# Two edits around the expert loop of a two-layer transformer block: where the first raw layer 1 weights are loaded, and how many expert row loads stand ahead of the first row gather

## The chip, the cores and the metric

The kernel runs on one core of one Trainium2 chip. The metric is the device time of one execution in microseconds. The times shown are the median of 3 runs, 1384.66 us (1382.70 to 1385.36), and one profiled execution, from which every row below is taken.

## The reference

Input x has 8 batches of 256 positions with 256 channels (2048 tokens). Two residual layers are computed in fp32:

```
x = x + lightning_attention_0(layernorm(x))      16 heads of 16, decay by head
x = x + moe(layernorm(x))                        64 experts, top 8 of a softmax, FFN 96, capacity 512 rows an expert
x = x + lightning_attention_1(layernorm(x))      16 heads of 128, RMS norm, sigmoid gate
x = x + silu_gated_ffn(layernorm(x))             hidden 1024
```

In the mixture of experts a token's row goes to the buffers of its eight experts; each expert multiplies its 512 rows by a gate and an up matrix, then by a down matrix; the token's result is the sum of its eight result rows, each times its softmax weight.

## The kernel before

The tensor y_rows in device memory holds 512 rows for each of the 64 experts. Layer 0 (up to about 230 us) scatters normalized token rows into it. Then comes the expert stage (to about 585 us), and after it layer 1, in four steps of two batches each.

**Precision.** Every large product is made of three matmuls on pairs of a high and a low part: ScalarE writes the high part (a rounding copy), VectorE the low part (value minus high part). For weights of layer 1 this is `high_part(n)` and `low_split(n)`: they read the tile `raw` (two places) and write the tile `ring` (five places).

**The expert stage.** Each engine runs its own program, in order; semaphores join them.
- GpSimd: `load_rows(e, s)` (L622) waits until TensorE has transposed the rows of expert e-2 (semaphore b_x_ps), then issues the 512 KB load of expert e's rows from y_rows into `xg[s]`, two places in turn.
- TensorE: `b_trans(e+1)` (L866, 8 transposes), `b_hidden(e)` (L878, 12 matmuls), `b_out(e-1)` (L891, 12 matmuls), expert after expert. `b_trans(e)` waits for the rows of e and for the low part of the rows of e-1.
- ScalarE and VectorE: high and low parts of the rows (L1295, L1739) and of the expert's weights, SiLU and product of the hidden values, copies of the results (L1177, L1770).
- SyncE: `expert_step(e)` loads the weights of expert e+4 and stores the result rows of e-1 over its rows in y_rows (`store_expert`, L463), each store behind its two result copies.
- The last eleven experts stand outside the loops of ScalarE, VectorE and SyncE. After experts 53, 55, 57, 59 and 61, ScalarE and VectorE also split one 512 KB unit of layer 1 weights (`SPLIT_EARLY`, lines L1288 and L1539). SyncE fills `raw`: units 0 and 1 by `load_raw(0)` and `load_raw(1)` between its loop (experts up to 52) and the straight part, unit m+2 after the split of unit m. `load_raw(0)` and `load_raw(1)` wait for nothing. The SyncE loop begins with step 13, behind the store of expert 11, when all column sends of layer 0 have landed.

**From experts to layer 1.** Tokens of a batch q collect their result rows in eight gathers `gather_rows(q, k)`, k from 0 to 7, each of two indirect DMAs (L654, 128 rows of 1 KB each), issued by GpSimd. Column k of a token may refer to any expert up to 56+k, so `gather_stored(q, k)` (L659) first waits until the stores of the experts up to 56+k have landed. The places are 16 for batches 0 and 1, so that none of these gathers waits for a place. GpSimd's order by hand is

```python
for k in range(4):
    load_rows(E - 4 + k, k % 2)
    if k > 0:
        gather_stored(1, k - 1)
    gather_stored(0, k)
for k in range(3, TOPK - 1):
    gather_stored(1, k)
    gather_stored(0, k + 1)
```

which gives: rows 60, gather (0,0), rows 61, gathers (1,0) (0,1), rows 62, (1,1) (0,2), rows 63, (1,2) (0,3), (1,3) (0,4) and so on to (0,7). VectorE adds the gathered rows, weighted, to X (`d_combine`, L1780): (0,0) after expert 61, (0,1) after 62, (0,2) in 63, the rest after 63. When (0,7) is added, it takes the statistics of batch 0; GpSimd computes the reciprocal root (L581), VectorE normalizes, TensorE transposes (L706) and begins the value products of layer 1 (L960). From the sum of (0,6) on, TensorE runs 21 small filling matmuls (L713, `keep_warm`).

Of the kernel before, what the change touches and what calls it, by code (L numbers as in the profile page):

```python
# [24 lines left out]
E, TOPK, FE = 64, 8, 96  # L25
# [87 lines left out]
def build(nc, x, consts, ids, w0, b0qk, b0v, w0out, b0out, slopes0, gatew, moe_in, moe_down,  # L113
          slopes1, w1, norm1, identity, out,
          xhat_rows, slot_ids, y_rows):
    with ExitStack() as ctx:
# [233 lines left out]
        def raw_pieces(kind, i):  # L350

            if kind == "O":
                at = VG * PART + H1 * (HW + D) + FW
                return [(at + j * (FW + D), D) for j in range(2)]
            at = {"V": i * PART, "H": VG * PART + i * (HW + D),
                  "F": VG * PART + H1 * (HW + D) + i * (FW + D)}[kind]
            return [(at, unit_words(kind, i))]
# [74 lines left out]
        def _(sp):  # L432
# [43 lines left out]
            def load_raw(m):  # L476

                if m >= 2:
                    sp.wait_ge(S["d_wlo"], m - 1)
                at = 0  # L480
                for start, n in raw_pieces(*UNITS[SPLITS[m]][1:]):
                    sp.dma_start(raw[:, m % 2, at:at + n], w1[:, start:start + n]).then_inc(raw_loaded[m % 2], 16)
                    at += n
# [25 lines left out]
            def expert_pair(i, odd):  # L509
                expert_step(i * 2 + 1, 1, 3 if odd else 1)  # L510
                expert_step(i * 2 + 2, 0, 0 if odd else 2)
# [6 lines left out]
            def move_unit(n):  # L518
# [6 lines left out]
                if m + 2 < len(SPLITS) and n >= SLOTS:  # L525
                    load_raw(m + 2)

            with sp.Fori(TOPK // HOMES + 1, E // HOMES - 3) as j:
                expert_pair(j * 2, 0)
                expert_pair(j * 2 + 1, 1)  # L530
            load_raw(0)
            load_raw(1)
            for e in range(E - 11, E):
                expert_step(e, e % 2, e % HOMES if e + HOMES < E else None)
                if e - 1 in SPLIT_EARLY:
# [48 lines left out]
        def _(pool):  # L584
# [37 lines left out]
            def load_rows(e, s):  # L622
                if not isinstance(e, int) or e >= B2:
                    pool.wait_ge(S["b_x_ps"], e - 1)
                    pool.wait_ge(b_rows[s], (e - s) * 8)
                    pool.sem_inc(S["pool_carrier"], 1)
                pool.dma_start(xg[s], y_rows[bass.ds(e * CAP, CAP), :].rearrange("(p c) d -> p c d", c=CT)  # L627
                               ).then_inc(b_rows[s], 16)
# [19 lines left out]
            def gather_rows(q, k):  # L648

                after(pool, "d_comb_steps", combined_before(gather_step(q, k)))  # L650
                pool.sem_inc(S["pool_carrier"], 1)
                for t in range(TB):
                    c = column(t, k)
                    pool.indirect_dma_start(  # L654
                        gathered(gather_step(q, k), t), None, y_rows,
                        bass.IndirectOffsetOnAxis(ap=SLOT[:, q, c:c + 1].bitcast(U32), axis=0),
                        bounds_check=E * CAP - 1, oob_is_err=False).then_inc(d_row[q % 2][k], 16)

            def gather_stored(q, k):  # L659
                top_expert = E - TOPK + k  # L660
                pool.wait_ge(b_stored[0], 16 * (top_expert // 2 + 1))
                pool.wait_ge(b_stored[1], 16 * ((top_expert + 1) // 2))
                pool.sem_inc(S["pool_carrier"], 1)
                gather_rows(q, k)

            for k in range(4):
                load_rows(E - 4 + k, k % 2)
                if k > 0:
                    gather_stored(1, k - 1)
                gather_stored(0, k)  # L670
            for k in range(3, TOPK - 1):
                gather_stored(1, k)
                gather_stored(0, k + 1)
            rsqrt(pool, "d_var3", "d_rstd3", var[:], rstd[:], 1)
# [1396 lines left out]
```

## Time and profile before

| | |
|---|---|
| median of 3 runs | 1384.66 us |
| profiled execution | 1386.12 us, of which the span is 1384.4 us |
| TensorE matmul busy | 1276.3 us, 92% of the span |
| VectorE, ScalarE busy | 56%, 43% |
| GpSimd busy | 30% |
| chain that ended last | 75% TensorE, 7% issue, 6% GpSimd, 4% VectorE, 4% DMA, 2% ScalarE |

The profile names an engine's instructions by line, and the idle time ahead of one with what ended it in brackets ("[3.40 <-DVE experts_r L1739]": 3.40 us idle, ended by VectorE's instruction of L1739). PE is TensorE, DVE VectorE, ACT ScalarE, POOL GpSimd, SPq the DMA issues of SyncE. The granted clock (PEclk) is a share of TensorE's full clock. Idle time of an engine counts only where the chain to the end runs through it.

### The profile page before, as it was taken

The numbers are of one execution on the slowest core, as the hardware profiler recorded it, in microseconds if no ns is written. First come the engines' busy times: TensorE is split into PE (matmuls) and PEld (weight loads), VectorE is DVE, ScalarE is ACT, GpSimd is POOL, SyncE is SP. The second block draws the span as 40 slices with busy tenths as digits, with TensorE's granted clock in tenths as the row PEclk, the third lists the DMA queues.
The fourth block names the chain that finished last, engine by engine and source line by source line (L and its number), as shares of the span: only waits on it lengthen the run. The fifth ranks groups of instructions, "written<-read, shape, count | busy, mean of one in ns | idle before, by whom it ended". The sixth has DMA issues, their size and how long they took to land.

```text
span 1384.4 us, 22810 instructions
## 1 busy us (share of the span) xinstructions
PE 1276.3 (92%) x7686; PEld 1073.8 (78%) x7686; DVE 768.7 (56%) x1682; ACT 590.0 (43%) x1121; POOL 409.8 (30%) x414
## 2 busy tenths in 40 slices
PE   4898874899999998678999999999999999999998
PEld 3566643788888886567888788888888888888887
DVE  4698874777777777634764344534235533233343
ACT  4232214566666666324544443333333334333232
POOL 1067777511101111651631303611206311011100
PEclk9999986999999999879999999999999999999999
DMA  9994234788887887756765485533656424433255
GB/s 304 423 381 140 96 127 154 246 278 263 264 270 259 266 268 258 259 214 223 259 221 175 145 304 175 204 109 107 213 183 208 173 108 154 151 125 118 86 202 185
DMA packets 79937, 287.15 MB, mean 207 GB/s; under 512 B 11888, under 2 KB 29040, under 8 KB 66928
## 3 DMA queue, kind: packets, MB, share of 16 engines
q1 hardware_dynamic: 57488, 216.86, 45.1%
q0 software_dynamic: 21504, 67.13, 14.3%
q10 hardware_dynamic: 864, 2.12, 0.4%
q8 instruction: 47, 0.77, 0.2%
q14 instruction: 34, 0.28, 0.1%
HBM read 172.81 MB, written 113.25 MB: 207 GB/s over the span
## 4 chain that ended last, share of the span: by engine, by line
PE 75%; issue 7%; POOL 6%; DVE 4%; DMA 4%; ACT 2%; POOLq 0%; another core or an unknown queue 0%; ACTq 0%; SPq 0%; DVEq 0%
PE bank L969 16%; PE bank L878 10%; PE bank L973 8%; PE bank L1026 6%; PE bank L960 6%; POOL y_rows L556 5%; PE bank L891 5%; PE bank L1000 4%; PE bank L1011 4%; PE bank L866 3%; PE bank L1072 3%; PE bank L1001 2%; PE bank L1012 2%; DMA raw<-in_w 1%; DMA experts<-y_rows 1%
## 5 line engine op out<-in xcount | busy, mean ns | idle before, releaser
L969 PE MATMUL bank<-layer_r,ring 128*128 128x512 f32 x1024 | 288.8, 404 | 3.9 <-issue 2.4
L692 POOL TENSOR_TENSOR layer1b<-layer1b 128x512 f32<-128x512 f32 x60 | 77.2, 1287 | 452.4 <-ACT layer1b L1423 452.4
L969 PEld LDWEIGHTS bank<-layer_r,ring 128*128 128x128 f32 x1024 | 182.2, 190 | 36.5 <-issue 3.1
L878 PE MATMUL bank<-experts_r 128*96 128x512 f32 x768 | 197.5, 407 | 0.5 <-DVE experts_r L1745 0.5
L878 PEld LDWEIGHTS bank<-experts_r 128*96 128x96 f32 x768 | 123.6, 165 | 46.8 <-DVE experts_r L1745 0.7
L973 PE MATMUL bank<-layer_r,ring 128*128 128x512 f32 x512 | 158.9, 392 | 0.0
L556 POOL DMA_INDIRECT y_rows<-layer0b x128 | 132.3, 1034 | 59.5 <-issue 55.0
L1409 ACT ACTIVATE layer1b<-bank 128x512 f32<-128x512 f32 x128 | 76.2, 597 | 164.4 <-PE bank L973 164.3
L1869 DVE SCALAR_TENSOR_TENSOR layer1b<-layer1b,bank 128x512 f32<-128x512 f32 x64 | 44.0, 687 | 164.0 <-ACT layer1b L1423 164.0
L654 POOL DMA_INDIRECT rows<-y_rows,SLOT x104 | 112.4, 1081 | 41.9 <-issue 41.9
L973 PEld LDWEIGHTS bank<-layer_r,ring 128*128 128x128 f32 x512 | 96.4, 188 | 22.0
L1862 DVE TENSOR_TENSOR layer1b<-bank,D 128x256 f32<-128x256 f32 x128 | 54.3, 424 | 103.7 <-PE bank L1001 103.3
L1026 PE MATMUL bank<-ring,layer_r 128*128 128x256 f32 x768 | 107.1, 289 | 1.8 <-DVE layer_r L1539 1.5
L627 POOL DMA_DIRECT2D experts<-y_rows x64 | 35.0, 547 | 246.6 <-PE bank L866 235.1
L891 PEld LDWEIGHTS bank<-experts_r 96*128 96x128 f32 x768 | 100.6, 190 | 8.9 <-DVE experts_r L1763 1.6
L891 PE MATMUL bank<-experts_r 96*128 96x256 f32 x768 | 102.3, 283 | 1.4 <-DVE experts_r L1763 1.4
L1026 PEld LDWEIGHTS bank<-ring,layer_r 128*128 128x128 f32 x768 | 95.5, 190 | 3.3 <-DVE layer_r L1539 3.3
L1739 DVE TENSOR_TENSOR experts_r<-bank,experts_r 128x512 fp32r<-128x512 f32 x128 | 81.9, 679 | 21.4 <-ACT experts_r L1295 21.4
L960 PE MATMUL bank<-ring,layer_r 128*128 128x512 f32 x384 | 92.4, 396 | 0.1
L1177 ACT ACTIVATE layer_r<-layer1b 128x512 fp32r<-128x512 f32 x96 | 60.4, 630 | 72.8 <-PE bank L1026 36.1
L1177 ACT ACTIVATE experts_r<-experts 96x512 fp32r<-96x512 f32 x64 | 40.5, 632 | 104.9 <-DVE experts L1757 102.7
L1539 DVE TENSOR_TENSOR layer_r<-layer1b,layer_r 128x512 fp32r<-128x512 f32 x96 | 66.0, 687 | 34.2 <-ACT layer_r L1177 34.2
(149 smaller groups left out, 2190.0 us busy)
## 6 DMA issues: line engine op xcount, KB each, us to landing
ring<-wsplit SPq DMA_DIRECT2D x64, 1024.0 KB, 4.8
y_rows<-D SPq DMA_DIRECT2D x32, 1024.0 KB, 38.6
experts<-y_rows POOLq DMA_DIRECT2D x64, 512.0 KB, 5.3
y_rows<-experts SPq DMA_DIRECT2D x64, 512.0 KB, 3.5
wsplit<-ring SPq DMA_DIRECT2D x20, 1024.0 KB, 5.0
ring<-wsplit SPq DMA_DIRECT2D x18, 768.0 KB, 5.0
experts<-in_moe_in SPq DMA_DIRECT2D x64, 192.0 KB, 4.7
raw<-in_w SPq DMA_DIRECT2D x20, 512.0 KB, 6.2
```

Of the source, the lines that this page charges most:

```text
L556: pool.indirect_dma_start(y_rows, bass.IndirectOffsetOnAxis(ap=scat[b % SENDS][:, c:c + 1].bitcast(U32), axis=0), xh2[b % SENDS][:, c // T ...
L654: pool.indirect_dma_start(gathered(gather_step(q, k), t), None, y_rows, bass.IndirectOffsetOnAxis(ap=SLOT[:, q, c:c + 1].bitcast(U32), axi ...
L692: pool.tensor_tensor(ssq, ssq, sq[h % 2], ALU.add).then_inc(S["d_ssq"], 1)
L878: ins = pe.matmul(bank[2 + 2 * s + w][0:FE, :], W[s][:, at:at + FE], x_[s][:, c, :], start=(n == 0), stop=(n == 3 * DC - 1))
L891: ins = pe.matmul(bank[6 + n][:, t * D:(t + 1) * D], h[s][0:FE, q * P:(q + 1) * P], W[s][0:FE, WE:], start=(k == 0), stop=(k == 2))
L960: ins = pe.matmul(bank[1 + n % 5][:, :], x_[:, c, t * P:(t + 1) * P], W[:, c * 512:(c + 1) * 512], start=(k == 0), stop=(k == 3 * DC - 1))
L969: pe.matmul(o, high(unit)[:, c * step + at:c * step + at + P], x_[:, c, :], start=(c == 0 and x_ is hi), stop=False)
L973: ins = pe.matmul(o, low(unit)[:, c * step + at:c * step + at + P], hi[:, c, :], start=False, stop=(c == DC - 1))
L1026: ins = pe.matmul(bank[6 + t // 2][:, t % 2 * D:(t % 2 + 1) * D], g[h % 2][:, t * P:(t + 1) * P], W[:, at:at + D], start=(h == 0 and t % 2 ...
L1177: nc.scalar.activation(dst, src, ACT.Copy).then_inc(S[done], 1)
L1409: ins = nc.scalar.activation(qkD[h % 2][:, i, :], bank[1 + i][:, :], ACT.Silu)
L1739: nc.vector.tensor_tensor(xlo[s][:, c, :], bank[c][:, :], xhi[s][:, c, :].bitcast(F32), ALU.subtract).then_inc(S["b_xlo"], 1)
```

## The change

It moves two calls on SyncE from behind its expert loop to ahead of it, and reorders GpSimd's last row loads and first gathers: rows 60, 61, 62, then gather (0,0), rows 63, then (1,0), (0,1), (1,1), (0,2) and so on as before. Nothing is added or taken away.

```diff
+            load_raw(0)
+            load_raw(1)
             with sp.Fori(TOPK // HOMES + 1, E // HOMES - 3) as j:
                 expert_pair(j * 2, 0)
                 expert_pair(j * 2 + 1, 1)
-            load_raw(0)
-            load_raw(1)
             for e in range(E - 11, E):
...
-            for k in range(4):
-                load_rows(E - 4 + k, k % 2)
-                if k > 0:
-                    gather_stored(1, k - 1)
-                gather_stored(0, k)
-            for k in range(3, TOPK - 1):
+            for e in range(E - 4, E - 1):
+                load_rows(e, e % 2)
+            gather_stored(0, 0)
+            load_rows(E - 1, 1)
+            for k in range(TOPK - 1):
                 gather_stored(1, k)
                 gather_stored(0, k + 1)
```

## Rows read from the trace of the kernel before

**Rows 1.** Waits from 480 to 640 us: waiter, releaser, total, times, longest.
```profile
PE bank L713 <- DVE X L1780: 9.6, 1, 9.6
PE bank L866 <- DMA experts<-y_rows: 7.0, 1, 7.0
```

**Rows 2.** Timeline of TensorE: start, length, line; the transposes of experts 55 to 62.
```profile
515.26 1.04 PE L866 MATMUL bank<-ident,experts 128*128 128x128 f32 x8
...
523.89 1.29 PE L866 MATMUL bank<-ident,experts 128*128 128x128 f32 x8 [3.40 <-DVE experts_r L1739]
...
530.62 1.04 PE L866 MATMUL bank<-ident,experts 128*128 128x128 f32 x8
...
535.69 1.04 PE L866 MATMUL bank<-ident,experts 128*128 128x128 f32 x8
...
545.84 1.04 PE L866 MATMUL bank<-ident,experts 128*128 128x128 f32 x8
...
558.06 1.96 PE L866 MATMUL bank<-ident,experts 128*128 128x128 f32 x8 [6.99 <-DMA experts<-y_rows]
...
565.12 1.04 PE L866 MATMUL bank<-ident,experts 128*128 128x128 f32 x8
```

**Rows 3.** Timelines of SyncE's queue and of ScalarE: raw loads and first split.
```profile
512.55 1.10 SPq L482 DMA_DIRECT2D raw<-in_w  x2
520.32 1.06 ACT L1288 ACTIVATE ring<-raw 128x1024 fp32r<-128x1024 f32 x1 [4.02 <-DMA raw<-in_w]
```

**Rows 4.** Timeline of GpSimd, 537 to 597 us: row loads and gathers.
```profile
537.37 0.54 POOL L627 DMA_DIRECT2D experts<-y_rows  x1 [4.41 <-PE bank L866]
547.75 1.37 POOL L654 DMA_INDIRECT rows<-y_rows,SLOT  x1 [9.85 <-issue]
...
550.45 0.58 POOL L627 DMA_DIRECT2D experts<-y_rows  x1
551.33 1.04 POOL L654 DMA_INDIRECT rows<-y_rows,SLOT  x1 [0.30 <-issue]
...
553.99 1.96 POOL L654 DMA_INDIRECT rows<-y_rows,SLOT  x1 [0.30 <-issue]
...
561.55 1.00 POOL L654 DMA_INDIRECT rows_first<-y_rows,SLOT  x1 [1.05 <-DMA y_rows<-experts]
...
571.79 1.19 POOL L654 DMA_INDIRECT rows_first<-y_rows,SLOT  x1 [4.73 <-issue]
...
595.58 1.00 POOL L654 DMA_INDIRECT rows_first<-y_rows,SLOT  x1 [0.30 <-issue]
```

**Rows 5.** Timeline of SyncE's queue: the stores of experts 11 and 56.
```profile
308.90 0.34 SPq L463 DMA_DIRECT2D y_rows<-experts  x1
...
542.86 0.34 SPq L463 DMA_DIRECT2D y_rows<-experts  x1
```

**Rows 6.** Timeline of GpSimd, 596 to 602 us: the root behind gather (0,7).
```profile
601.09 0.72 POOL L581 TENSOR_TENSOR rstd<-var,half 128x2 f32<-128x2 f32 x1 [4.51 <-DVE var L1494]
```

**Rows 7.** Timeline of VectorE: low parts of the rows of experts 55, 57, 58, 59.
```profile
522.55 1.28 DVE L1739 TENSOR_TENSOR experts_r<-bank,experts_r 128x512 fp32r<-128x512 f32 x2
...
533.76 1.28 DVE L1739 TENSOR_TENSOR experts_r<-bank,experts_r 128x512 fp32r<-128x512 f32 x2
...
538.40 1.28 DVE L1739 TENSOR_TENSOR experts_r<-bank,experts_r 128x512 fp32r<-128x512 f32 x2
...
544.38 1.28 DVE L1739 TENSOR_TENSOR experts_r<-bank,experts_r 128x512 fp32r<-128x512 f32 x2
```

**Rows 8.** Row load issued between 508 and 513 us, and its landing.
```profile
L627 POOL DMA_DIRECT2D experts<-y_rows x1: 537/537/537, 512.1 to 512.1; - x1
DMA to landing us min/median/max: 7.9/7.9/7.9
```

**Rows 9.** Busy time by stretch: length, PE, PEld, DVE, ACT, POOL, PEclk, DMA.
```profile
571.70:584.10 12.40, 10.42 (x58) 8.27 (x56) 9.78 (x19) 5.96 (x12) 9.87 (x9) 0.94 0.64 213
584.10:596.60 12.50, 2.88 (x14) 2.88 (x14) 6.57 (x15) 0.00 (x0) 9.74 (x10) 0.50 0.55 178
```

## The prediction

> **What bounds the kernel now.** I read the page first (TensorE busy 92% of the span), so that only the places where TensorE is idle or slow on the chain can move much; then the list of waits around the end of the expert stage, then the timelines of TensorE, ScalarE, VectorE, SyncE and GpSimd there. The reader is to see three holes in TensorE between 515 and 600 us.
>
> Hole A: a steady expert takes TensorE 5.07 us from one transpose to the next (530.62 to 535.69), but 8.63 us from 515.26 to 523.89, and the next expert 6.73 us, because the work after the pause ran on a reduced clock [rows 2]. Lost: 3.56 + 1.66 = 5.2 us. The cause: ScalarE stood 4.02 us before its first split for a raw load issued at 512.55 [rows 3]; VectorE's split and low part come behind it, and TensorE's transpose behind that.
>
> Hole B: from 545.84 to 558.06 are 12.22 us and from there to 565.12 are 7.06 us [rows 2], so 7.15 + 1.99 = 9.1 us lost. TensorE waited 7.0 us for expert rows [rows 1]. GpSimd issued that load (expert 61) only at 550.45, behind gather (0,0), which had stood since 537.9 for the store of expert 56 and started at 547.75 [rows 4].
>
> Hole C: after the last expert TensorE waits 9.6 us for the combined rows [rows 1]. This is the one that decides what A and B are worth. GpSimd issues 18 indirect DMAs without a real pause from 571.79 to 596.58 [rows 4]; the last two are gather (0,7), and behind them come its landing, the sum, the statistics and the root at 601.09 [rows 6], which layer 1 needs. The end of the expert stage is therefore bound by GpSimd's row of gathers, not by TensorE.
>
> **The change part by part.** The sum is made on the profiled execution: where does the end of the last gather before the root (596.58) go? All that follows depends on it and is unchanged, so I carry the shift to the end at full value.
>
> Raw loads. Nothing new is issued, the two loads go to about 309 us, behind the store of expert 11 at 308.90 [rows 5]. On SyncE they cost the same 1.10 us of issue [rows 3], now ahead of the weight loads of expert 17, which are needed four experts later: 0. ScalarE's 4.02 us vanish. Without them the low part that ended at 522.55 + 1.28 = 523.83 ends at 519.81 [rows 7], before TensorE is ready for it at 515.26 + 5.07 = 520.33: hole A is gone.
>
> But VectorE is then the close second. Between the ends of its low parts it needs 4.64 us without a split (533.76 to 538.40) and 5.98 us with one (538.40 to 544.38) [rows 7], 10.62 us for two experts, where TensorE needs 10.15 us. So the lead shrinks 0.47 us a pair. Low parts end at 519.81, 524.45, 530.43, 535.07, 541.05, 545.69 and 551.67 (experts 55 to 61). Transposes of 56 to 59 start at 520.33, 525.41, 530.48, 535.56; that of 60 would be ready at 540.63 but starts at 541.1 (0.06 us behind the low part, as at 523.89), that of 61 at 546.2, that of 62 at 551.7. About 0.9 us of the gain of A is given back as small pauses.
>
> What the moved loads meet at 309 us: a row load issued beside them. At 512.05 the same neighbourhood gave a landing of 7.9 us [rows 8]. A row load is issued one transpose and 0.64 us after a transpose starts (535.69 + 1.04 to 537.37 [rows 2, 4]) and needed two experts after that start, so it has 10.15 - 1.68 = 8.4 us. It fits by 0.5 us at best: I take 0; the bounds are 0 and 5.2 us, the price of hole A.
>
> Row loads and gathers. Rows 61 are then issued at about 535.56 + 1.68 = 537.2 and have 9 us: hole B is gone. Rows 62 go at 541.1 + 1.68 = 542.8, done 543.4 with the 0.58 us of such an issue [rows 4]. Gather (0,0) needs the store of expert 56. That followed the low part of expert 58 (539.68) by 3.18 us, and the gather the store by 4.89 us [rows 4, 5, 7]; with the low part at 535.07 the gather could go at 543.1. So it goes at 543.4 + 0.30 = 543.7, 4.1 us earlier than before, and takes 2.7 us with its partner. Rows 63 wait for the transpose of 61: 546.2 + 1.68 = 547.9, done 548.4, and the next gather starts at 548.75. GpSimd's wait here, 1.5 us, delays all gathers behind it.
>
> Now 28 indirect DMAs are left. Before, they lay between 551.33 and 596.58, 45.25 us; less two row loads of 0.58, less the idle time beyond the usual 0.30 gap (0.75 before 561.55, 4.43 before 571.79) are 38.9 us, 1.39 us each [rows 4]. Both idle times were waits for stores (experts 58 and 59), which come some 4.5 and 13 us earlier now. I went through the rest: store 60 would go near 560 and gather (0,4) starts at 568; store 63 near 573, gather (0,7) at 585. No gather waits. The row ends at 548.75 + 38.9 = 587.65: **8.9 us earlier** than 596.58. TensorE, ScalarE and VectorE end the experts some 13 us earlier; 4 to 5 us of that turn into a longer wait in hole C.
>
> The gathers' own pace is the largest unknown. The best would be 1.30 us each (28 x 1.30 = 36.4, gain 11.4). The worst: one took 1.96 us at 553.99 [rows 4]; if four more do, the gain is 5. They lie beside a busy VectorE in much the same number as before: the stretch with VectorE busy 9.78 of 12.4 us held 9 gathers, the one with 6.57 of 12.5 us held 10 [rows 9], so 1.38 against 1.25 us each. I keep 1.39.
>
> A rule that speaks against the reorder: the Trainium skill, SBUF — State Buffer, section "Who interferes with whom", has GpSimd unable to write the descriptors of its DMAs while VectorE holds the shared port pair in a two-port mode. By that rule a denser row of gathers beside expert work stretches; the two stretches [rows 9] differ by 0.13 us a gather, so they show little of it.
>
> **The rivals.**
> - R1, the holes add up: A and B are TensorE time, so 5.2 + 9.1 = 14.3 us are saved (1370.3 us). For it: both are on the chain now. Against it: GpSimd's unbroken row to 596.58 with TensorE already waiting 9.6 us. It needs gathers below 1.2 us each.
> - R2, the raw loads win nothing: at 309 us they push a row load past its 8.4 us and open hole A there, or ScalarE waits at its first split for something that the raw wait covered. Then gain and loss of 5.2 us cancel and 8.9 - 5.2 = 3.7 us remain (1381.0 us). For it: the landing of 7.9 us. Against: it still fits, and the weights have four experts of lead.
> - R3, slower: gathers are starved beside the expert work. GpSimd issues some 19 indirect DMAs before VectorE's expert work ends. If each costs 2.26 us (the 1.96 of one row and its gap) in place of 1.39, that is 19 x 0.87 = 16.5 us, so 7.6 us slower (1392.3 us). It decides from 0.47 us more each on. Against: the 0.13 us a gather between the stretch with a busy and with a half idle VectorE [rows 9].
> - R4, the clock: TensorE now waits some 14 us before layer 1, where it waited 9.6. The granted clock was already 0.50 (1.2 of 2.4 GHz) in that wait [rows 9], and the filling matmuls are tied to the sum of (0,6), so they keep their distance to layer 1. I expect nothing; were the rise later by some microseconds, half of these are lost. It is inside the range.
>
> **How the numbers follow.** Forecast 0.74: the profiled execution goes from 1386.12 to 1377.2 us; the median shown is 1.46 us lower, so 1384.66 - 8.9 = 1375.8 us. Its own bounds are 1373.3 (gathers at 1.30) and about 1379.7 (four slow gathers). R1 0.09 (1370.3), R2 0.09 (1381.0), R3 0.04 (1392.3), anything else 0.04. The range takes in R1 and R2: 1370.0 to 1381.5. A measurement of this kernel tells about 0.2%, 2.8 us, from no change: faster 0.91 (forecast, R1, most of R2), same 0.05 (part of R2 and of the rest), slower 0.04.
>
> **What would show it.** In the profile after: ScalarE's first split without a wait for the raw load; no pause of TensorE over 1 us between experts 53 and 62, and small ones ended by VectorE's low part near experts 60 and 62; no wait of TensorE for expert rows; the first gather near 543.7 and gathers in an unbroken row from 548.7 to near 587.7; the root near 592; TensorE's wait before the filling matmuls 13 to 14 us instead of 9.6. Wrong would make me: a gather row that ends much off 587.7 (R1 or R3), a pause near 315 us (R2), or a change of over 2 us between the root and the end.

## The result, and the profile after

The changed kernel takes 1379.91 us (median of 20 runs, 1377.20 to 1384.28), the kernel before beside it 1385.16 us (20 runs, 1382.07 to 1391.28): ratio 0.9964, 95% interval 0.9954 to 0.9973, so 5.0 us faster (3.7 to 6.4). I had forecast 8.9 us faster. Two later series of the same kernel, each beside the kernel before on its chip, gave 0.9946 (0.9926 to 0.9966) and 0.9946 (0.9932 to 0.9961), 7.5 us. They rest on only 7 and 6 executions of the changed kernel, and the intervals of all three series overlap; by the medians the three gains are 5.3, 5.6 and 6.5 us.

The span went from 1384.4 to 1379.1 us. The line numbers of the code behind the change are one lower (L1739 is now L1738). TensorE, the transposes of experts 55 to 62 and the filling matmuls, timeline of the changed kernel (answers [rows 2]):

```profile
518.83 1.04 PE L865 MATMUL bank<-ident,experts 128*128 128x128 f32 x8
...
523.91 1.04 PE L865 MATMUL bank<-ident,experts 128*128 128x128 f32 x8
...
544.59 1.09 PE L865 MATMUL bank<-ident,experts 128*128 128x128 f32 x8 [0.22 <-DVE experts_r L1738]
...
549.71 1.04 PE L865 MATMUL bank<-ident,experts 128*128 128x128 f32 x8
...
555.20 1.09 PE L865 MATMUL bank<-ident,experts 128*128 128x128 f32 x8 [0.26 <-DVE experts_r L1738]
...
590.30 5.07 PE L712 MATMUL bank<-ident 128*128 128x128 f32 x30 [15.64 <-DVE X L1779]
```

Holes A and B are gone; the pauses left for TensorE are two of a quarter microsecond, ended by VectorE's low part, ahead of the transposes of 60 and 62. Hole C has grown from 9.6 to 15.6 us. ScalarE's first split no longer waits (answers [rows 3]):

```profile
519.78 1.05 ACT L1287 ACTIVATE ring<-raw 128x1024 fp32r<-128x1024 f32 x1
```

GpSimd's timeline of the changed kernel (answers [rows 4, 6]):

```profile
540.81 0.54 POOL L627 DMA_DIRECT2D experts<-y_rows  x1 [4.54 <-PE bank L865]
...
549.19 1.41 POOL L654 DMA_INDIRECT rows<-y_rows,SLOT  x1 [2.35 <-issue]
...
551.91 0.59 POOL L627 DMA_DIRECT2D experts<-y_rows  x1
552.80 2.06 POOL L654 DMA_INDIRECT rows<-y_rows,SLOT  x1 [0.30 <-issue]
...
563.48 1.97 POOL L654 DMA_INDIRECT rows_first<-y_rows,SLOT  x1 [0.30 <-issue]
...
591.73 1.00 POOL L654 DMA_INDIRECT rows_first<-y_rows,SLOT  x1 [0.31 <-issue]
597.23 0.72 POOL L581 TENSOR_TENSOR rstd<-var,half 128x2 f32<-128x2 f32 x1 [4.50 <-DVE var L1493]
```

From 552.80 to 592.73 the gathers follow each other with the usual gap of 0.30 us, and the root is computed 4.50 us behind them as before (4.51): the gathers bound the end of the expert stage, as forecast. Where the time went is best read against two marks in each profile, the first transpose of the expert stage and the transpose of expert 55:

| stretch, us | before | changed | difference |
|---|---|---|---|
| start to first transpose of the experts | 232.09 | 235.90 | +3.8 |
| from there to the transpose of 55 | 283.17 | 282.93 | -0.2 |
| from there to the end of gather (0,7) | 81.32 | 73.90 | -7.4 |
| from there to the end | 787.82 | 786.37 | -1.5 |

So the place that was changed gave 7.4 us, and layer 0, where no instruction was changed, took 3.8 us more in this execution. There GpSimd's wait for the last zero fills of y_rows was longer: 2.95 us before, ending at 112.46 us, and in the changed kernel (GpSimd's timeline):

```profile
117.93 0.97 POOL L556 DMA_INDIRECT y_rows<-layer0b  x1 [9.87 <-DMA y_rows<-D]
```

### The profile page after: what moved, and what is told of

Read it like the earlier page. It is cut to its first block, busy times and chain, and to the rows that moved or that the text cites. A ratio compares the mean times of both kernels' runs of the same rounds, so it can differ in the third digit from the quotient of the medians.

```text
span 1379.1 us, 22810 instructions
## 1 busy us (share of the span) xinstructions
PE 1270.3 (92%) x7686; PEld 1067.6 (77%) x7686; DVE 767.9 (56%) x1682; ACT 589.1 (43%) x1121; POOL 409.5 (30%) x414
## 3 DMA queue, kind: packets, MB, share of 16 engines
q10 hardware_dynamic: 864, 2.12, 0.4%
## 4 chain that ended last, share of the span: by engine, by line
PE 77%; issue 6%; POOL 6%; DVE 4%; DMA 3%; ACT 2%; another core or an unknown queue 1%; ACTq 0%; POOLq 0%; DVEq 0%; SPq 0%
PE bank L968 16%; PE bank L877 12%; PE bank L972 8%; PE bank L890 6%; PE bank L1025 6%; PE bank L959 6%; POOL y_rows L556 5%; PE bank L999 4%; PE bank L865 4%; PE bank L1010 4%; PE bank L1071 3%; PE bank L1000 2%; PE bank L1011 2%; DMA raw<-in_w 1%; PE bank L734 1%
## 5 line engine op out<-in xcount | busy, mean ns | idle before, releaser
L877 PE MATMUL bank<-experts_r 128*96 128x512 f32 x768 | 194.5, 402 | 1.5 <-DVE experts_r L1744 1.5
L1738 DVE TENSOR_TENSOR experts_r<-bank,experts_r 128x512 fp32r<-128x512 f32 x128 | 81.8, 679 | 16.5 <-ACT experts_r L1294 16.5
```

The lines of the kernel that those rows point to most:

```text
L877: ins = pe.matmul(bank[2 + 2 * s + w][0:FE, :], W[s][:, at:at + FE], x_[s][:, c, :], start=(n == 0), stop=(n == 3 * DC - 1))
L1738: nc.vector.tensor_tensor(xlo[s][:, c, :], bank[c][:, :], xhi[s][:, c, :].bitcast(F32), ALU.subtract).then_inc(S["b_xlo"], 1)
```

## The experiments

Theory G: GpSimd's row of gathers bounds the end of the expert stage. Rival R1: TensorE's holes add up. Rival S came from the table above: the changed program makes layer 0 longer and so gives part of its gain back. Each kernel ran beside the kernel before on the same chip: the first four kernels on one, the next three on another, the next four on a third, and the last by itself.

**Raw loads alone.**

```
+            load_raw(0)
+            load_raw(1)
             with sp.Fori(TOPK // HOMES + 1, E // HOMES - 3) as j:
...
-            load_raw(0)
-            load_raw(1)
```

> Only the two raw loads move ahead of SyncE's loop; row loads and gathers stand as before. Theory G (GpSimd's gathers bound the end of the expert stage): hole A is gone, the store of expert 56 and gather (0,0) come 4.6 us earlier against the transpose of expert 55, hole B stays as long as it was, so the last gather ahead of the root lies 76.7 us behind the transpose of 55 (81.3 before) and the time falls by 4.6 us, ratio 0.9967. Rival R2 (the moved loads win nothing): ratio 1.000, with a pause of TensorE over 3 us near 315 us or at the first split. Rival S (something in the changed program makes layer 0 some 4 us longer, and it is the moved loads): the first transposes of the expert stage start near 236 us in place of 232, and the ratio is 0.999 to 1.000.

Measured: 0.9983 (0.9965 to 1.0002), an interval that holds both the forecast 0.9967 and no change; the profile tells more. The first gather lies 27.75 us behind the transpose of 55 (32.49 before), 4.7 us earlier as forecast. The last one ends 77.82 us behind it, 3.5 us earlier and not 4.6. The load of rows 61 landed in 8.2 us (7.5 before), so that hole B was longer, 7.76 us, and GpSimd's two waits for stores within the row grew by 1.0 us together (TensorE's timeline):

```profile
561.17 1.97 PE L866 MATMUL bank<-ident,experts 128*128 128x128 f32 x8 [7.76 <-DMA experts<-y_rows]
```

No pause near 315 us, here or in the changed kernel, whose row load beside the raw loads landed in 6.1 us: R2 is out. But its profile has the start of the experts at 237.25, which spoke for S.

**Order alone.** The diff of the change without the moved raw loads.

> Only GpSimd's order changes; the raw loads stay behind SyncE's loop. Theory G: hole A stays (3.4 us of pause at the transpose of 56), hole B is gone; the first gather still waits for the store of expert 56 and starts 32 to 34 us behind the transpose of 55 (32.5 before), and from there 30 indirect DMAs at 1.39 to 1.43 us and one row load follow without a pause, so the last one ends 77.5 to 78.5 us behind that transpose: 3 to 4 us gained, ratio 0.9971 to 0.9978. Rival R1 (TensorE's holes add up): 9.1 us gained, ratio 0.9934. Rival S, if it is the new order that makes layer 0 longer: first transposes near 236 us and a ratio of about 1.000.

Measured: 0.9971 (0.9958 to 0.9985), last gather 76.71 us behind the transpose of 55, 4.6 us earlier, start of the experts 232.78. That is G's size (3 to 4 us forecast, 4.0 us by the ratio) and not the 9.1 us of R1. TensorE's pause of hole A was 2.12 us here, where it had been 3.40, and the granted clock stayed at 1.00 behind it. 3.5 and 4.6 make 8.1 us, the two together gave 7.4.

**The changed kernel again, and the kernel before against itself.**

> The changed kernel once more, for a second profile of layer 0. Theory G with chance in layer 0: the last gather ahead of the root ends 73 to 75 us behind the transpose of 55 as in the first profile; the first transposes of the expert stage start anywhere between 232 and 236 us, according to how late the zero fills of y_rows land. Rival S: they start near 236 us again, while the two kernels with one part and the kernel before stay near 232. Ratio 0.994 to 0.997.

> The kernel before against itself: ratio 1.000, with an interval that tells how well these rounds resolve. Its profile gives a second start of the expert stage: rival S wants it near 232 us, chance in layer 0 allows 232 to 236 us.

Measured: 0.9946 (0.9926 to 0.9966) and 0.9993 (0.9979 to 1.0007). End of the gathers 73.70 and 81.08 us behind the transpose of 55, start of the experts 235.93 and 232.76. By now three profiles with early raw loads had the start of the experts at 236 to 237 us, and three with late ones at 232 to 233. S was not to be dismissed by argument.

**Batch 0's gathers first, with raw loads early and late, and raw loads midway.** The first:

```
-            for k in range(TOPK - 1):
-                gather_stored(1, k)
-                gather_stored(0, k + 1)
+            for q, k in ((1, 0), (0, 1), (0, 2), (1, 1), (0, 3), (0, 4), (1, 2), (0, 5), (0, 6), (1, 3),
+                         (0, 7), (1, 4)):
+                gather_stored(q, k)
             rsqrt(pool, "d_var3", "d_rstd3", var[:], rstd[:], 1)
-            gather_rows(1, TOPK - 1)
+            for k in range(5, TOPK):
+                gather_rows(1, k)
```

> The changed kernel with a new order of gathers: those of batch 0, which the root of batch 0 needs, stand ahead of four of batch 1; gather (0,7) is the 12th of 16 and not the 15th. Theory G: GpSimd's gather row bounds, so (0,7) goes as soon as the store of expert 63 has landed, its end is 63 to 65 us behind the transpose of 55 (73.8 with the change), the first root 10 us earlier; the second half of batch 0 and 1 is then short of batch 1's rows for some 2 us, and the time is 7 to 9 us below that of the changed kernel, ratio to before 0.989 to 0.990. Rival: the end of the experts (stores, TensorE) bounds and GpSimd only fills it: (0,7) can't go earlier, and the ratio stays at 0.995.

Measured: 0.9977 (0.9960 to 0.9993), a miss. From the transpose of 55 to the end it took 865.4 us, the changed kernel 860.3 to 861.5 in its three profiles. The first root did come earlier, 73.4 us behind the transpose of 55 (78.4 with the change), though by 5 us and not by 10, since gather (0,6) stood 3.07 us for the store of expert 62. But the second root came at 91.6 us in place of 88.8, and TensorE stood 5 us for it in the middle of layer 1's first values (its timeline):

```profile
608.93 1.03 PE L706 MATMUL bank<-ident,layer 128*128 128x128 f32 x4 [5.00 <-DVE layer L1502]
```

Batch 1's gathers are needed within 10 us of the first root. Counted from the transpose of 55, the last of them was issued only 0.5 us later than with the change, but it landed in 7.7 us in place of 5.4: SyncE's stores of layer 1, which follow the first root, had begun at 592.32 us, ahead of it. The kernel with one gather more behind (0,7), below, meets the same. The second is the same kernel with the raw loads back behind the loop:

> The new order of gathers with the raw loads back behind SyncE's loop. Theory G: with the gathers off the path, hole A of 5.2 us counts almost whole, so this kernel is 4.5 to 5.2 us slower than the one with early raw loads, ratio to before 0.992 to 0.994. Rival S (the early raw loads make layer 0 longer by 3.5 us): its experts start near 232.5 us, those of the kernel with early raw loads near 236, and the two differ by only 1 to 2 us.

Measured: 0.9994 (0.9978 to 1.0011), 2.4 us above its sister; the second root lies 3.3 us later behind the transpose of 55 (94.9 and 91.6). That is less than the 4.5 us that I had expected of hole A. I put it down to batch 1's gathers, which bind in both; besides, hole A cost only 3.9 us in this profile. The two intervals overlap, so the ratios alone don't tell the two kernels apart. Its experts started at 237.76 us, with late raw loads, and those of its sister at 231.69, with early ones: the reverse of what S asks. The third has the loop of SyncE cut at its middle and the two loads there:

> The changed kernel with the two raw loads not ahead of SyncE's loop but half way through it (behind the store of expert 31). Theory G with chance in layer 0: the same 73.8 us from the transpose of 55 to the end of the gathers, no wait for a raw load at the first split, ratio 0.994 to 0.996. If the neighbourhood of the loads mattered, there would be a pause of TensorE near 410 us. Rival S in its narrow form (the place just ahead of the loop): experts start near 232.5 us and the ratio is 0.992 to 0.993; in the wide form (any program with the loads earlier) near 236 us.

Measured: 0.9951 (0.9934 to 0.9969), end of gathers at 73.87 us, no pause near 410 us, start at 232.64.

**One fill more**, a direct test of what moves the start of the experts:

```
+                if j == ROW_FILLS - 1:
+                    sp.dma_start(wsplit[0].rearrange("p a b -> (p a b)").rearrange("(e n) -> e n", e=E),
+                                 zeros).then_inc(S[done], 16)
                 sp.dma_start(pieces[j], zeros).then_inc(S[done], 16)
...
-            wait_ge(S["last_rows_cleared"], 16 * (ROW_FILLS // 4))
+            wait_ge(S["last_rows_cleared"], 16 * (ROW_FILLS // 4 + 1))
```

> The kernel before with one more 1 MB zero write (to a part of wsplit that is not yet in use) ahead of the last zero fill of y_rows. Theory of chance in layer 0: the last fills land 2.5 us later, the wait for them ends behind 116.5 us in most executions, and the experts start near 236 us in its profile in place of 232; ratio 1.000 to 1.002. If the start of the experts has nothing to do with the fills, it stays at 232 to 233 us with the wait ending later.

Measured: 1.0046 (1.0026 to 1.0065), 6 us slower (3.9 by the medians), more than forecast; single executions went up to 1399.6 us. In the profile the wait was 10.64 us and ended at 118.92 us, and the experts started at 236.44.

Over all 14 profiles of this study the end of that wait and the start of the experts go together (us; raw loads early marked e, late marked l):

| wait ends | 112.5 l | 114.4 l | 114.9 e | 115.1 e | 115.5 l | 115.8 e | 115.9 e | 116.8 e | 116.9 e | 117.0 e | 117.4 e | 117.9 e | 118.9 l | 119.9 l |
|---|---|---|---|---|---|---|---|---|---|---|---|---|---|---|
| experts start | 232.1 | 232.8 | 231.3 | 232.6 | 232.8 | 231.7 | 232.2 | 235.0 | 235.9 | 234.2 | 237.3 | 235.9 | 236.4 | 237.8 |

Up to 116 us the lateness is absorbed; behind it the experts start 2 to 5.6 us later than 232.2, the middle of the others. Early and late raw loads stand on both sides, and the experts start at 234.0 us on average in the nine profiles with early ones and at 233.8 in the four with late ones and no added fill. S has fallen as a rule; whether the changed program falls on the late side somewhat more often (its own three profiles all did, those of the kernel before twice did not) is not settled by these counts.

**Gathers of batch 1 into GpSimd's wait.** After gather (0,7) GpSimd stood 4.5 us for the statistics.

```
-            for k in range(TOPK - 1):
+            for k in range(TOPK - 3):
                 gather_stored(1, k)
                 gather_stored(0, k + 1)
+            gather_stored(0, TOPK - 2)
+            gather_stored(0, TOPK - 1)
+            gather_rows(1, TOPK - 3)
+            gather_rows(1, TOPK - 2)
             rsqrt(pool, "d_var3", "d_rstd3", var[:], rstd[:], 1)
```

> The changed kernel with gathers (1,5) and (1,6) behind (0,7) instead of ahead of it; before, GpSimd stood 4.5 us for the statistics there. Theory G: the end of gather (0,7) comes 5.4 us earlier, the two gathers of batch 1 fill GpSimd's wait, the first root comes 4.2 to 5.0 us earlier (73.4 to 74.2 us behind the transpose of 55, 78.4 with the change) and the second as much, so 4 us less than the changed kernel, ratio 0.991 to 0.993. Rival (what is behind the root, the landing of batch 1's gathers beside layer 1's first ring stores, takes over): 0 to 2 us.

Measured: 0.9918 (0.9905 to 0.9931), 1374.53 us, **faster than both kernels**; the changed kernel beside it had 0.9946, 3.9 us more. From the transpose of 55 to the end it took 855.9 us, 5.2 us less than the changed kernel beside it. Both roots come 4.4 us earlier (73.99 and 84.28 us behind the transpose of 55; the changed kernel beside it 78.35 and 88.63), and GpSimd's wait is gone (its timeline):

```profile
590.57 0.74 POOL L581 TENSOR_TENSOR rstd<-var,half 128x2 f32<-128x2 f32 x1
```

The changed kernel as the third of its kind in this series:

> The changed kernel a third time, beside the next three. 73.7 to 73.9 us from the transpose of 55 to the end of the gathers; experts start near 232.5 us if the wait for the last zero fills ends ahead of 116.5 us, near 236 us if it ends later. Ratio 0.994 to 0.996.

Measured: 0.9946 (0.9932 to 0.9961), 73.84 us, start at 234.98 with the wait ending at 116.83.

**One gather more behind (0,7).** (1,4) too is placed behind (0,7), and (1,6) behind the root.

> As the kernel with two behind, but gather (1,4) too stands behind (0,7), and (1,6), (1,7) behind the root. Theory G: the first root comes 7 us earlier than with the change, the second only 4 us, since the number of gathers ahead of it is the same; TensorE then waits 1 to 2.5 us for batch 1, and the time is within 2 us of that with two behind, ratio 0.990 to 0.993.

Measured: 0.9945 (0.9928 to 0.9961), no better than the change, a miss. From the transpose of 55 to the end it took 859.1 us, between the changed kernel (861.1) and two behind (855.9). The first root came at 73.12 us, only 0.9 us earlier than with two behind (one gather took 2.86 us, beside additions of VectorE that follow each other from 582.86 to 585.31 us), and the second at 88.46, 4.2 us later. VectorE stood for the last gathers (its timeline):

```profile
604.31 0.88 DVE L1784 SCALAR_TENSOR_TENSOR X<-rows_first,WGT,X 128x256 f32<-128x256 f32 x2 [4.17 <-DMA rows_first<-y_rows,SLOT]
```

SyncE's five 1 MB ring stores of layer 1 begin behind the first transposed batch, at 594.52 us. The gathers issued from 595.2 on landed in 7.3 to 7.6 us, where the last two of the changed kernel, issued ahead of its stores, took 3.0 and 5.4 (instructions of the gather's line in that stretch, and their landing):

```profile
L654 POOL DMA_INDIRECT rows_first<-y_rows,SLOT x2: 1076/1128/1179, 595.2 to 596.7; - x2
...
DMA to landing us min/median/max: 7.3/7.5/7.6
```

The forecast had priced their issue and not their landing. The gathers that the second root needs should be on their way before those stores.

**Split in halves.** One term of the prediction was off: 28 gathers took 39.9 us, not 38.9. Part of the excess over 1.0 us of instruction and 0.30 of gap are gathers that take longer: in the changed kernel's profiles two of them take 2.0 us, in the kernel before one, and each of these starts 0.07 to 0.14 us behind VectorE's 1.23 us split of a weight unit. VectorE's timeline of the changed kernel (the gathers are those of 552.80 and 563.48 above; the two lines between are explained below):

```profile
552.72 1.23 DVE L1538 TENSOR_TENSOR ring<-raw,ring 128x1024 fp32r<-128x1024 f32 x1
...
555.06 0.55 DVE L1744 TENSOR_TENSOR experts_r<-experts,experts_r 128x384 fp32r<-128x384 f32 x1
...
558.51 1.28 DVE L1738 TENSOR_TENSOR experts_r<-bank,experts_r 128x512 fp32r<-128x512 f32 x2
...
563.35 1.22 DVE L1538 TENSOR_TENSOR ring<-raw,ring 128x1024 fp32r<-128x1024 f32 x1
```

```
                     words = unit_words(kind, i)
-                    ins = low_part(low(n)[:, 0:words], src[:, 0:words], high(n)[:, 0:words])
+                    step = words // 2 if n in (3, 4) else words
+                    for at in range(0, words, step):
+                        ins = low_part(low(n)[:, at:at + step], src[:, at:at + step], high(n)[:, at:at + step])
```

> The changed kernel with the low parts of two weight units (those split after experts 59 and 61) written by two VectorE instructions of 512 words each in place of one of 1024 words (1.23 us). In every profile the gather that starts 0.07 to 0.14 us behind such an instruction takes 1.96 to 2.08 us, other gathers take 1.0 us. Theory L (a gather reads its slots from SBUF, VectorE's subtraction has two operands there, and the gather waits for it to end): a gather that starts within the first half waits only for that half, so the two long ones shrink from 2.0 to 1.3 to 1.6 us, and the 28 gathers take 38.9 to 39.3 us in place of 39.8. Rival D (the long gathers are long for something at that place of their own, such as their number or the data's path): they stay at 2.0 us. VectorE needs some 0.15 us more a unit in both. Ratio to before 0.994 to 0.997 in both theories.

Measured: 0.994 (0.9914 to 0.9965), 28 gathers in 38.6 us, end at 72.58 us behind the transpose of 55 (73.7 to 73.9 with the change). The two long ones took 1.52 and 1.47 us (GpSimd's timeline):

```profile
549.43 1.52 POOL L654 DMA_INDIRECT rows<-y_rows,SLOT  x1 [0.35 <-issue]
...
560.74 1.47 POOL L654 DMA_INDIRECT rows_first<-y_rows,SLOT  x1 [0.30 <-issue]
```

The gather is held up by VectorE's instruction: its length sets the delay. That the two operands in SBUF matter is read from the trace of the changed kernel. A gather that starts 0.11 us behind L1744 (both operands in SBUF) ends 0.87 us behind the end of that instruction; one that starts in the middle of L1738, which reads one of its operands from a bank of PSUM, takes the plain 1.00 us (GpSimd's timeline):

```profile
555.17 1.31 POOL L654 DMA_INDIRECT rows<-y_rows,SLOT  x1 [0.30 <-issue]
...
559.40 1.00 POOL L654 DMA_INDIRECT rows<-y_rows,SLOT  x1 [0.30 <-issue]
```

Theory L holds. The Trainium skill, SBUF — State Buffer, states it: in "Who interferes with whom", that a VectorE instruction with two SBUF inputs contends with a GpSimd instruction that reads SBUF, and in "Summary: rules for kernel authors", that the second one to issue waits until the first has finished. The trace agrees, 2.06 us beside a whole instruction, 1.5 us beside half of it, 1.0 us beside one with an operand in PSUM. I had weighed only the two-port half of that section, and dismissed it.

## Why the prediction came out as it did

- Hole A: right. ScalarE's 4.02 us wait is gone, the transpose of 56 starts 5.08 us behind that of 55, and no row load came late beside the moved loads (6.1 and 6.7 us, 8.4 us allowed). Its price of 5.2 us came from one profile, and is the largest of five: with late raw loads the same two experts lost 2.4, 2.4, 3.9 and 4.1 us in the other four. The reduced clock behind the pause does not stand in rows 2; the trace has it, 0.75 from 523.9 to 530.6 us.
- VectorE as the close second: right. Pauses ahead of the transposes of 60 and 62, and the transpose of 61 lies 30.88 us behind that of 55 (forecast 546.2 - 515.26 = 30.9).
- Hole B: right, no wait for expert rows is left.
- Start of the gathers: wrong by a term that was covered. Gather (0,0) started 30.4 us behind the transpose of 55, not 28.4. I had carried over the 4.89 us from the store of expert 56 to the gather. That store, issued at 541.73, landed in 6.4 us (3.8 before) beside the row load that the new order puts in front of it (540.81), and in 5.6 and 5.8 us in the two repeats. Over all profiles, that store took 4.8 to 6.4 us in the ten with the new order of row loads, and 3.8 to 4.1 us in the four with the old one. It cost little, since the load of rows 63 behind it was no earlier where the first gather was: it went 33.08 us behind the transpose in the first profile and 33.02 in both repeats, where the first gather came 0.6 to 0.9 us earlier. The second gather pair started at 33.97, where 33.5 was forecast: 0.5 us. The load of rows 63 went 2.15 us behind the start of the transpose of 61 in the repeats, not 1.68; what held it is open.
- Pace of the gathers, the term that I had called the largest unknown: 39.9 us for 28 in place of 38.9. One more of them meets VectorE's split, 1.0 us. This is R3's mechanism, at a sixteenth of R3's price of 16.5 us.
- Both together: 73.9 in place of 72.4 us, a gain of 7.4 in place of 8.9 in the place of the change. The step from there to the whole kernel, "I carry the shift to the end at full value", fits the ratios of the two repeats (7.5 us each) and midway (6.8), and does not hold in the series of the result, which has the most executions (5.0, 3.7 to 6.4). The medians, 5.3, 5.6 and 6.5 us, lie 1 to 2 us below the 7.4 in all three series. Chance in layer 0 of 2 to 5.6 us an execution is seen in the profiles, and the added fill shows that late fills cost time; that it made the difference between 5.0 and 7.4 is argued, not shown. I had named no case for stretches ahead of the change.
- R1 is out: TensorE ends its experts 13.4 us earlier against the transpose of 55 (the transpose of 63 at 41.5 in place of 54.9), and the row of gathers turned all but 7.4 us of that into hole C, 15.6 us long; forecast were 13 to 14.
- R4: no loss. From the last gather to the end are 786.37 us, 787.82 before; the repeats (787.8 and 787.3) show no gain there either.

## What to carry to other kernels

When two engines' holes close at once, ask first which queue is already full behind them: here GpSimd's row of indirect DMAs at 1.4 us each set what 14.3 us of TensorE's idle time were worth. Then look for an idle place within that queue. Two gathers put into the wait for a statistic brought both roots 4.4 us forward without touching the number of gathers, while pushing a third one behind lost most of it again to transfers landing beside layer 1's first stores. And compare profiles from a mark inside the stage that was changed, since another stage can differ by more than the edit is worth.

## What the runs showed of the hardware

- An indirect gather that starts within 0.14 us behind a 128x1024 subtraction of VectorE with both operands in SBUF takes 1.96 to 2.08 us in place of 1.0, and 1.5 us behind one of 512 words. A gather that starts within a 128x512 subtraction with an operand in PSUM takes 1.00 us (559.40 in the changed kernel).
- The 512 KB store of expert 56 lands in 3.8 to 4.1 us when no row load is under way (four profiles) and in 4.8 to 6.4 us when a 512 KB row load was issued 0.4 to 0.9 us ahead of it (ten profiles). Gathers that land in 2.8 to 3.0 us at the end of the row of the kernel before take 7.3 to 7.7 us beside five 1 MB stores.
- The 32 zero fills of 1 MB let GpSimd go on at 112.5 to 118 us from execution to execution of an unchanged stretch of code (and at 119.9 once). Up to 116 us this costs nothing, and beyond it the experts start 2 to 5.6 us later.
